# A fused decoder layer: one more pair of weight tiles made during the projection, one fewer in the feed-forward stage

## What was changed

One more duo is made in the projection stage, so that `EARLY`, the number of duos made before the feed-forward stage, goes from 16 to 17; the feed-forward stage makes 16 instead of 17. The extra three stages lie in the passes over v, one in each of the first three. Nothing else is edited; the total of tiles is the same.

```diff
-A_DUOS = 11
+A_DUOS = 12
 B_DUOS = 4
 X_DUOS = 1
 X_AHEAD = 2
 EARLY = A_DUOS + B_DUOS + X_DUOS
...
-RUNS = [3, 3, 1, 1, 4, 4, 1, 1, 3, 4, 4, 4]
+RUNS = [3, 3, 1, 1, 4, 4, 1, 1, 4, 5, 5, 4]
```

## The program it belongs to

```python
x = layernorm(x + attn(x, Wq, Wk, Wv, Wo))            # causal, rotary, 16 heads; x is 2 x 512 x 1024
x = layernorm(x + fake_quant(x) @ fake_quant(ctx))    # 1024 x 1024 per batch
def dequant4(codes, absmax):                          # 4-bit codes held as int32, 64 to a scale
    return NF4[codes].reshape(o, i // 64, 64) * absmax[:, :, None]
Wg, Wu, Wd = dequant4(g...).T, dequant4(u...).T, dequant4(d...).T   # 1024 <-> 2752
y1 = x @ Wg + x @ g_lora_a @ g_lora_b
y2 = x @ Wu + x @ u_lora_a @ u_lora_b
h = relu(y1) * y2
x = layernorm(x + h @ Wd + h @ d_lora_a @ d_lora_b)
```

## Baseline

| | |
|---|---|
| time, median of 3 runs | 435.92 us (435.48 to 455.85) |
| profiled execution | 438.0 us |
| its span, slowest core (core 0) | 435.8 us; the other seven 425.2 to 430.2 |
| PE busy | 347.2 us, 80% |
| DVE (VectorE) busy | 323.5 us, 74% |
| ACT (ScalarE) busy | 294.3 us, 68% |
| POOL (GpSimd) busy | 184.0 us, 42% |
| 270 to 410 us, feed-forward | PE 119.8, DVE 118.0, ACT 129.1 busy of 140 |

### Profiler output for the unedited kernel

The page is one execution under the profiler, slowest core; times in us unless marked ns, Lnnn a source line. Parts: engine busy times, 40 slices in busy tenths (PEclk is TensorE's granted clock), DMA queues, the critical chain, the costliest instruction groups (busy, mean ns, idle before and its releaser), DMA issues. The chain is left out here.

```text
span 435.8 us, 3739 instructions; the slowest of 8 cores (425.2 to 435.8 us)
## 1 busy us (share of the span) xinstructions
PE 347.2 (80%) x1088; PEld 174.0 (40%) x1094; DVE 323.5 (74%) x387; ACT 294.3 (68%) x348; POOL 184.0 (42%) x106
## 2 busy tenths in 40 slices
PE   1999499979999847878678355959999979779493
PEld 0345454664444314544443123424444434245161
DVE  0448758898666759799992479887888789788844
ACT  1556347765878738487891143999899999999910
POOL 1032216323444438556850044445654565456520
PEclk9999699989999997899989866988999999999798
DMA  8999995798665589347474335769647465352001
GB/s 240 307 338 290 293 303 194 208 265 289 226 193 185 180 211 341 125 145 234 145 244 168 116 153 136 282 253 362 233 146 298 144 208 185 105 195 96 0 2 48
DMA packets 26644, 88.07 MB, mean 202 GB/s; under 512 B 3712, under 2 KB 4864, under 8 KB 26560
## 3 DMA queue, kind: packets, MB, share of 16 engines
q1 hardware_dynamic: 25472, 83.64, 59.7%
q10 hardware_dynamic: 1152, 4.19, 2.8%
HBM read 76.29 MB, written 8.91 MB: 196 GB/s over the span
## 5 line engine op out<-in xcount | busy, mean ns | idle before, releaser
L225 POOL TENSOR_TENSOR ring<-ring,scale_rows 128x1024 f32<-128x1024 f32 x65 | 153.0, 2375 | 202.2 <-DVE ring L199 141.5
L199 DVE SCALAR_TENSOR_TENSOR ring<-terms,ring 128x1024 f32<-128x1024 f32 x132 | 158.2, 1221 | 44.8 <-ACT terms L183 44.3
L183 ACT ACTIVATE terms<-code 128x1024 f32<-128x1024 int32 x132 | 134.3, 1020 | 33.4 <-DVE ring L199 31.0
L199 DVE SCALAR_TENSOR_TENSOR ring<-terms,code 128x1024 f32<-128x1024 f32 x66 | 78.5, 1216 | 21.1 <-ACT terms L183 20.8
L1003 PE MATMUL gu<-ring,x2T 128*128 128x512 f32 (+1 forms) x192 | 82.1, 582 | 5.7 <-ACT h L1089 2.9
L167 ACT ACTIVATE ring<-code 128x1024 f32<-128x1024 int32 x66 | 68.9, 1043 | 16.9 <-DMA code<-in_codes 16.9
L183 ACT ACTIVATE terms<-ring 128x1024 f32<-128x1024 f32 x66 | 66.3, 1019 | 13.7 <-DVE ring L199 13.4
L393 PE MATMUL qkv_acc<-x_all,w_qkv_slots 128*128 128x512 f32 x128 | 58.5, 619 | 9.9 <-DMA w_qkv_slots<-in_w_qkv 9.9
L1003 PEld LDWEIGHTS gu<-ring,x2T 128*128 128x128 f32 x192 | 37.0, 198 | 49.1 <-issue 42.7
L395 PE MATMUL qkv_acc<-w_qkv_slots,x_all 128*128 128x512 f32 x96 | 41.9, 592 | 0.0
L393 PEld LDWEIGHTS qkv_acc<-x_all,w_qkv_slots 128*128 128x128 f32 x128 | 25.2, 199 | 41.7 <-issue 31.0
(11 more groups left out here) (115 smaller groups left out, 309.9 us busy)
## 6 DMA issues: line engine op xcount, KB each, us to landing
code<-in_codes SPq DMA_DIRECT2D x58, 512.0 KB, 5.4
w_qkv_slots<-in_w_qkv SPq DMA_DIRECT2D x18, 512.0 KB, 8.8
spill<-ring SPq DMA_DIRECT2D x16, 512.0 KB, 7.1
late<-spill SPq DMA_DIRECT2D x16, 512.0 KB, 7.4
scale_rows<-in_scales SPq DMA_DIRECT2D x12, 512.0 KB, 6.4
ctx_raw<-in_ctx SPq DMA_DIRECT2D x8, 512.0 KB, 5.1
wo_slots<-in_w_o SPq DMA_DIRECT2D x8, 512.0 KB, 5.2
code<-in_codes ACTq DMA_DIRECT2D x8, 512.0 KB, 5.9
```

Source lines behind the costliest of these rows:

```text
L183: self.nc.scalar.activation(self.terms[:, p % 2], source, ACT.Prelu, scale=slope, bias=offset, alpha=below).then_inc(self.term_ready, 1)
L199: self.nc.vector.scalar_tensor_tensor(out=acc, in0=self.terms[:, p % 2], scalar=limit, in1=summand, op0=cut, op1=ALU.add).then_inc(self.st ...
L225: self.nc.gpsimd.tensor_tensor(acc, acc, rows, ALU.mult).then_inc(self.weight_ready, 1)
```

## A guess before measuring

ScalarE's tile-making under the projection's matmuls, and ScalarE and VectorE alternating before the feed-forward tail, were taken as bounds. The sum was 435.9 + 2.5 + 1.0 = 439.4 us; the forecast was 439.2 us, range 435.4 to 442.5.

## Timing with the edit

Change in run time: +1.5%.

The changed kernel took 443.05 us (median of 4 runs, 441.77 to 444.7) against 436.51 us for the kernel before on the same chip (median of 4, 435.48 to 455.85): a ratio of 1.0148, 95% interval 1.0099 to 1.0197, 6.5 us slower. The ratio leaves out one slow run on each side (444.7 and 455.85 us), without which the medians are 442.36 and 435.92 us. The 443.05 us lie 0.55 us above the upper end of the prediction's range. The profiled execution took 441.8 us, with a span of 439.6 us on its slowest core.

The account below looks back on a forecast made before the run.

Parts of the forecast that it names:

- Projection: Projection phase: 17 stages of 2.83 us and three copies on ScalarE, so the phase ends about 2.5 us later.
- Feed-forward: Feed-forward stage, up to the last product: last pair minus 1.4 us, multiplication by the scales ahead plus 2.4, net plus 1.0.
- The time on the other side: Feed-forward tail: if TensorE held the last chunk back, a pair ready earlier saves 8.5 us, giving 429.9 us.
- these two terms: Whole kernel: plus 2.5 us in the projection and plus 1.0 us in the feed-forward stage, on 435.9 us.

## Review

### Why the prediction was wrong

**The main cause.** The change adds a duo (a pair of weight tiles, made in three stages) where ScalarE and VectorE are nearly full (45.7 and 40.4 us busy of the 50 us of the passes over v), and takes one away where nothing waits for it, behind the last product of the hidden values. The projection phase ends 2.3 us later, since 17 stages and the copies no longer fit under TensorE's passes over v, and TensorE waits 3.7 us for them (1.4 before). The output projection takes 2.6 us longer: with `A_DUOS` one higher a 512 KB load of scale rows slides ahead of the output weights, and TensorE's wait for them rises from 1.0 to 3.1 us. And the feed-forward stage gives nothing back. From the scaling of x to the last product it takes 140.5 instead of 139.45 us, because the places at which the chunks of hidden values are finished are counted from `EARLY`, so the last product waits for as many duos as before. With these places moved three stages earlier the same stretch took 134.2 to 134.9 us, on another chip and on its six cores with a clock of 0.96 or 0.97 there. Measured in all: 443.05 against 436.51 us. The stretches are medians of the eight profiled cores; they sum to the measured difference, but the slowest core of the profile before lost only in the projection and in the feed-forward stage.

**Projection: the time right, the engine half right.** It was said that the phase would end 2.5 us later, from 17 stages of 2.83 us and three copies, 51.3 us up to the last copy of the values; 2.3 us were measured, and 50.5 us up to that copy. Two small errors offset each other: the copy came 2.0 instead of 2.7 us later, and the phase now ends 0.3 us further behind it, with VectorE's last step. It was written as ScalarE's work. With the copies moved to VectorE the phase ended no earlier (54.0 against 53.5 us from the last rotation of q and k, on cores with clock 1.00 of another chip): the 2.83 us of a stage belong to the two engines in turns.

**Feed-forward: right.** Plus 1.0 us was forecast, from a last duo that is 1.4 us shorter and the last multiplication of 2.35 us ahead of the last product; plus 1.05 us was measured on the cores' median, and the tail behind it stayed, 22.3 against 22.45 us. The parts came as forecast too: the steps of that duo took 1.2 us less, the multiplication ahead of the product 2.3 us more. The time on the other side, 429.9 us with the tail pulled in by a whole pair, did not come: TensorE waited 6.25 us for the last product, as it had before.

**The step that failed: the sum had only these two terms.** Attention and the output projection were put at nothing, without a reason: no sentence of the prediction asks what else the change moves. Between attention's first load and the last matmul with the output weights 3.25 us more pass. 0.7 us of these lie in attention's main part, within the scatter of its cores. The mask and the scalars of the cross product arrive late there, but with them loaded earlier the stretch did not shorten, so this part is open. 2.6 us lie in the output projection. Of them 1.2 us go to the moved load: over eight kernels and two chips, cores with a clock of 0.95 and more took 17.8 us there with the load ahead of the weights, and 16.6 with it in the cross product. The rest goes with a lower granted clock on four of the eight cores, 0.87 to 0.91 where all had 0.96 or more, whose cause was not isolated. With the missing terms the sum is 439.4 + 3.25 + 0.6 = 443.2 us, the 0.6 for the kernel before at 436.5 instead of 435.9 us, against 443.05 measured; as these terms were measured afterwards, this closes the account and tests nothing. With the row of loads read for both values of `A_DUOS`, the load would have been seen.

How the moved load delays those behind it can be read from the queue: with 512 KB more ahead of them the load of x landed after 6.9 instead of 5.0 us on one core, and the first of the output weights behind it after 6.1 instead of 4.0 us in the median of eight. The Trainium skill, "DMA: Bandwidth & Descriptors", section "Issuing engines are not separate DMA queues", says that all DMAs run on the same 16 DMA engines and interleave, whichever engine issues them. By that, giving the scale rows to another engine's queue would not take them out of the way, which no run here tried; a later place does, and with them in the cross product the wait was 0.9 us in the median of 24 cores of three kernels, against 2.2 us in 40 cores of five.

### What to carry to other kernels

When a pipeline's schedule is a list of places counted from a start, work taken out behind that start may bring nothing until the places move with it. Look first for the consumer that waits, and whether it waits for the work or for its place in an engine's order. A constant such as `A_DUOS` moves everything that is derived from it, loads included: list what crosses a phase border, and look at what then stands ahead of a load that someone waits for. Two engines that hand each other every tile are one resource: the pace of a stage is theirs together, and idle tenths on one of them are not room.

### What the runs showed of the hardware

The same code ran on two chips with different clocks. In the passes over v, with all eight cores in f32 matmuls, the first chip granted 1.00 (105 to 150 us, on all eight). On the second chip most cores had 0.81 there (105 to 150 us), and the stretch from the last rotation to attention took 66.3 us on most of them instead of 53.5. The level went by pairs of cores: in one profile cores 0 and 1 had 1.00 and cores 2 to 7 had 0.81. It lies between the two levels of 1.2 and 2.4 GHz, which the traces show as 0.50 and 1.00. The Trainium skill, "TensorE: Matmul & The Clock Gate", section "Seeing it yourself", has a peak-current limit of 13/16 (81.2 %) for a whole die once three of its cores run dense matmuls. The value agrees; that it comes whenever three cores do, and for the whole die, does not: neither trace from the first chip shows it, and on the second two cores of a die could be without it in the passes over v while the other two had it.

At that clock the balance of the kernel is another one. TensorE was busy for 60 of 60 us in the feed-forward stage (330 to 390 us), and the earlier places of the chunks brought about 1 us there: 143.4 and 144.7 us on the two cores with 0.81, where cores with 0.80 to 0.82 and the old places took 144.5 to 145.8. A schedule tuned at one clock is not tuned at the other.
